# The mask of a tile's scores moved behind the previous tile's output and state on VectorE

**Profiler page.** The page is one execution under the profiler, slowest core; times in us unless marked ns, Lnnn a source line. Parts: engine busy times, 40 slices in busy tenths (PEclk is TensorE's granted clock), DMA queues, the critical chain, the costliest instruction groups (busy, mean ns, idle before and its releaser), DMA issues. The chain is left out here.

```text
span 241.5 us, 6529 instructions
## 1 busy us (share of the span) xinstructions
PE 214.8 (89%) x1962; PEld 161.2 (67%) x1962; DVE 204.0 (84%) x646; ACT 179.7 (74%) x696; POOL 140.9 (58%) x243
## 2 busy tenths in 40 slices
PE   0896897599999999999999999999999999999930
PEld 0893442357677767768876886887687768757920
DVE  1789999987977997885999899989989996965880
ACT  2366866739988688877978799779779977969671
POOL 7344043756667778756667675867575765545430
PEclk9999799979999999999999999999999999999985
DMA  5990000000000000000000002000100100010123
GB/s 116 231 291 7 3 0 0 1 0 4 3 1 4 0 3 0 4 1 3 0 5 0 3 1 48 3 0 3 45 4 0 29 18 4 1 43 3 43 51 91
DMA packets 10199, 6.45 MB, mean 27 GB/s; under 512 B 864, under 2 KB 9856, under 8 KB 10160
## 3 DMA queue, kind: packets, MB, share of 16 engines
q1 hardware_dynamic: 10016, 5.77, 9.8%
q0 software_dynamic: 144, 0.21, 0.4%
HBM read 3.88 MB, written 2.10 MB: 25 GB/s over the span
## 5 line engine op out<-in xcount | busy, mean ns | idle before, releaser
L958 PE MATMUL bank<-x,sg 64*64 64x256 f32 x256 | 35.5, 397 | 0.0
L660 ACT ACTIVATE bank<-bank,rsn 128x512 f32<-128x512 f32 x32 | 21.1, 659 | 18.1 <-PE bank L859 18.1
L958 PE MATMUL bank<-xg,sg 64*64 64x256 f32 x256 | 33.4, 380 | 0.0
L1371 DVE TENSOR_TENSOR x<-bank,wx 128x512 f32<-128x512 f32 x32 | 21.8, 682 | 12.5 <-ACT bank L660 12.0
L946 PE MATMUL pair<-x,turned_bc 64*64 64x256 f32 x224 | 31.2, 398 | 0.0
L425 POOL TENSOR_TENSOR x_lo<-xnT_all,x_hi 128x128 fp32r<-128x128 f32 x32 | 14.8, 462 | 21.1 <-ACT x_hi L575 21.0
L453 POOL TENSOR_TENSOR rb<-mse,halfn 128x2 f32<-128x2 f32 x32 | 25.2, 788 | 2.5
L1054 PE MATMUL bank<-wo_sb,yt 128*128 128x128 f32 x128 | 22.8, 300 | 0.0
L495 POOL TENSOR_TENSOR frs<-fmo,halfn 128x8 f32<-128x8 f32 (+2 forms) x13 | 15.1, 1158 | 13.2 <-DVE fmo L1463 13.2
L649 ACT ACTIVATE junk<-bank 128x64 f32<-128x64 f32 x64 | 13.9, 228 | 11.8 <-DVE bc L1354 9.6
L958 PEld LDWEIGHTS bank<-xg,sg 64*64 64x64 f32 x256 | 18.1, 135 | 6.7 <-issue 0.7
(11 more groups left out here) (193 smaller groups left out, 726.5 us busy)
## 6 DMA issues: line engine op xcount, KB each, us to landing
x_all<-x SPq DMA_DIRECT2D x16, 128.0 KB, 3.9
out<-o_all SPq DMA_DIRECT2D x14, 128.0 KB, 2.4
cm<-consts SPq DMA_DIRECT2D x1, 640.0 KB, 6.2
w_sb<-w_in SPq DMA_DIRECT2D x1, 480.0 KB, 4.2
out<-o_all SPq DMA_DIRECT2D x4, 64.0 KB, 2.1
cm<-consts POOLq DMA_DIRECT2D x1, 128.0 KB, 4.0
wo_sb<-w_out SPq DMA_DIRECT2D x1, 128.0 KB, 4.7
bcb_sb<-bc_bias SPq DMA_DIRECT2D x1, 96.0 KB, 4.3
```

Source lines behind the costliest of these rows:

```text
L660: nc.scalar.activation(x_ps[:], x_ps[:], ACT.Silu, scale=rsn[:, par:par + 1]).then_inc(S["x_silu"], 1)
L958: mm = nc.tensor.matmul(y_ps[par][half(h)], sg[half(h), a, r], rx(x, r)[half(h)], start=start, stop=stop)
L1371: vec.tensor_tensor((x1, xg)[a][:, par].rearrange("p (a e) -> p a e", e=P), x_ps[:].rearrange("p (a e) -> p a e", e=P), wx[:, par, a].unsq ...
```

**Timings so far.**

| what | value |
|---|---|
| median of 3 runs | 243.71 us (243.37 to 243.84) |
| the profiled execution: its time, its span | 243.37 us, 241.5 us |
| PE (TensorE) busy | 214.8 us, 89% |
| DVE (VectorE) busy | 204.0 us, 84% |
| ACT (ScalarE) busy | 179.7 us, 74% |
| POOL (GpSimd) busy | 140.9 us, 58% |
| TensorE's turn of y (L1045) idle until DVE's y, last tile | 0.28 us |
| DVE idle ahead of the mask of tile 4, until ACT's cs_all | 1.04 us |

**Reference program.**

```python
sg = jnp.einsum('bclgn,bcmgrn->bclmgr', Cc, Bgc) * SCALE      # scores of token pairs
y_intra = jnp.einsum('bclmgr,bclmge,bcmgerp->bclgep', sg, dg, xgc) + ...   # dg masks m > l and decays
S = cd * S + s                                                # state, from chunk to chunk
y_inter = SCALE * jnp.einsum('bclgn,bclge,bcgenp->bclgep', Cc, dec_in, Sprev)
y = (y_intra + y_inter).reshape(B, T, D_INNER)
y = _rms(y * jax.nn.silu(z))
return y @ W_out
...
r = jax.nn.sigmoid(xr @ W_r.T)
out = r * (jnp.square(jax.nn.relu(xk @ W_k.T)) @ W_v.T)
```

**Patch.** In the path that is taken, VectorE's mask of tile n is issued after `gated_y` and `state` of tile n-1, and no longer before them. The operations, their data and their semaphores are the same.

```diff
             def step(n, q, general):
-                if within(n) and not general:
-                    mask(n)
                 if within(n - 1):
                     if general:
                         tokens_general(n - 1, (q - 1) % NQ, (q + 1) % 2)
                     gated_y(n - 1, (q - 1) % NQ, (q + 1) % 2, general)
                     if not general and carries(n - 1):
                         state(n - 1, (q - 1) % NQ)
-                if within(n) and general:
+                if within(n):
                     mask(n)
                 ffn(n)
```

**Outcome.** The edit cost 1.3% of the run time.

The kernel after takes 246.49 us (median of 4 runs, 246.12 to 247.05); before, in the same job, 243.54 us. The ratio is 1.0126, with a 95% interval of 1.0097 to 1.0153: 2.95 us slower.

The account below looks back on a forecast made before the run. The prediction took TensorE, busy for 89% of the span, as the bound, with VectorE close behind at 84%. Its terms summed 2.0 + 0.7 - 0.9 - 0.3 = +1.5 us, giving 245.2 us, range 243.8 to 246.4 us.

Parts of the forecast that it names:

- Two terms that were to give 1.2 us back: VectorE's wait for ScalarE's cosine table ahead of tile 4, absorbing some 0.9 us, and the last tile's earlier y, gaining 0.3 us.
- the mask slides by 0.67 us, and the turn needs 0.56 us from its start: Each step: sg comes 0.67 us later behind y and sp; TensorE's turn, when early, starts 0.56 us after sg started.
- the loaded tiles lose nothing: Later tiles, after 5 to 10: the turn comes 1.25 us or more after sg started, so nothing is lost.
- tiles 1, 3 and 4 lose 0.67 us each, 2.0 us together: TensorE's turn in these tiles follows sg directly and should slide by 0.67 us each, 2.0 us together.
- 0.1 us in each of tiles 5 to 10: The turn comes about 1.09 us after sg started and would need 1.23 us: about 0.1 us lost each, 0.7 us together.
- the wait of 1.04 us for the cosine table absorbs 0.9 us: Ahead of tile 4, VectorE's 1.04 us wait for ScalarE's cosine table may absorb some 0.9 us of the early delay.
- the last tile gains 0.3 us from the earlier y: At the last tile, TensorE's turn of y waits for y, finds it earlier and gains 0.3 us.

**Why the prediction was wrong.**

The prediction was 245.2 us with a range of 243.8 to 246.4 us; measured was 246.49 us. It forecast 1.5 us more, and the kernel lost 2.95 us. The direction held, and so did the mechanism of the loss, TensorE's turn waiting for the later mask. Two terms that were to give 1.2 us back gave nothing.

**The main cause.** TensorE's turn of the next tile writes the bank from which VectorE reads the scores, so it waits for the mask. With the mask behind two other VectorE instructions it comes 0.67 us later, and where TensorE was already waiting for it, or came just as it was ready, everything behind the turn slides. Four of the tiles, 1, 3, 4 and 8, took 2.36 us of it. With the turn moved to another bank and its wait for the mask replaced by one for y, which now stands where the mask stood, the late mask kept, the kernel took 242.89 us beside 243.83 us of before (ratio 0.9964, 0.9930 to 0.9997); with the turn in that other bank but the wait for the mask kept, 247.61 us (ratio 1.0142, 1.0104 to 1.0179). So it is this wait, and not that the late mask holds up its own tile's mixing or the next scores.

Why the wait is there at all: the Trainium skill, "PSUM — Partial Sum Buffer", section "PSUM bank collisions raise a hardware error", says that two engines mustn't touch the same bank and quadrant at once, even at different addresses, and that semaphores should guard banks. No run here takes the wait away while the bank is shared. What the runs show is its price.

**Right: the mask slides by 0.67 us, and the turn needs 0.56 us from its start.** Both held in the kernel after: sg starts 0.66 us after y (64.11 to 64.77), and the turn follows sg by 0.55 to 0.59 us in tiles 1 to 11. With the mask only behind y, 0.34 us late, the kernel lost 1.3 us (245.42 us beside 244.16 us), about half.

**Right: the loaded tiles lose nothing.** With the new order in tiles 11 to 31 alone the kernel took 243.97 us beside 244.16 us, ratio 0.9995 (0.9975 to 1.0016). In tile 15 the turn came 1.25 us after the mask started, and a shift of 0.67 us leaves 0.58 us, just what it needs.

**Right in size, but partly misread: tiles 1, 3 and 4 lose 0.67 us each, 2.0 us together.** They lost 0.56, 0.63 and 0.65 us, 1.84 us together, and tile 2 took 0.12 us that had been left out. The four waits for the mask before the change were in tiles 0, 1, 3 and 8 (1.46, 0.53, 0.33 and 0.25 us); the turn of tile 4 had waited for nothing and came, 0.57 us after the mask started, just when it could. What tile 1 lost is uncertain: in the kernel with the new order in tiles 11 to 31 alone, where nothing had changed yet, its turn moved by 0.60 us against that of tile 0.

**Right in sum by luck, wrong in place: 0.1 us in each of tiles 5 to 10.** The sum was to be 0.7 us and came to 0.82 us. Of it, 0.52 us entered in tile 8 alone; tiles 6, 7 and 10 took 0.13, 0.04 and 0.13 us, and tiles 5 and 9 nothing. Ahead of tile 8 VectorE had just done the residual of the first layer, and the turn already stood waiting 0.25 us for the mask before the change (0.92 us after). It belonged with tiles 1, 3 and 4 as the fourth of the waits. With the new order in tiles 1, 3, 4 and 8 alone the kernel took 247.01 us beside 244.16 us, ratio 1.0115 (1.0072 to 1.0159), which can't be told from the whole loss (ratio 1.0126).

**Wrong: the wait of 1.04 us for the cosine table absorbs 0.9 us.** The end of that wait was taken as a fixed point in time. But ScalarE issues that table in the same queue, behind its copies of the turned tiles, so the delay of the turn reached the table as well. The table started at 68.49 us instead of 67.02 us, and VectorE's wait stayed 1.04 us. The Trainium skill, "PSUM — Partial Sum Buffer", section "Engine vs sequencer instructions", has the queues of ScalarE, VectorE and GpSimd as strictly first in, first out; the trace agrees, with a table that slid by 1.47 us behind a turn that slid by 1.49 us.

**Wrong: the last tile gains 0.3 us from the earlier y.** The wait in the profile named y, and it was priced as if nothing else held the turn. TensorE's turn of y also waits for ScalarE's square of the last output, which ends within 0.03 us of y (212.09 and 212.12 us). With y earlier, the turn of y started 0.15 us after the end of that square, as before, and the turns were 2.89 us late at tile 30 and the turn of y of the last tile still 2.89 us (212.24 to 215.13).

Leaving out these two terms, the forecast's own sum is 2.0 + 0.7 = 2.7 us, or 246.4 us, which lies in the interval of the measured loss, 2.4 to 3.7 us. In the profiled executions 0.18 us of the loss stood at tile 0 already, ahead of which nothing was moved. Both terms are read off the timelines; no run isolates either.

**What to carry to other kernels.**

Reordering two instructions on one engine costs nothing where the engine waiting for the later one comes later than the whole shift anyway, and the whole shift where it already waits or comes just in time; so the distance from producer to consumer has to be read for each step and not as a mean or a total. A wait that is to absorb a delay does so only if what ends it isn't itself behind the delay: follow the releaser's own queue back first. And where a wait only guards a shared bank, moving one of the two tiles and dropping the wait can take it off the path, which here was worth as much as the order.

**What the runs showed of the hardware.**

Three VectorE instructions of 0.41 us each start 0.33 to 0.34 us apart when none of them waits (64.11, 64.44, 64.77), so one of them put ahead delays the next by 0.34 us and not by its duration.

From the start of a mask of 0.41 us to the start of a matmul that waits for it, 0.56 to 0.57 us pass in tiles 1, 3, 4 and 8 of all five kernels whose turn waits for the mask in the shared bank. In the kernel with the turn in another bank, waiting for two semaphores of VectorE, the mask's first and then the one of y, it was 0.67 to 0.68 us in tiles 2 to 11. There y had started 0.66 us ahead of the mask in the step of tile 3, so its wait was already met. With the turn in that other bank and only one of the two waits it was 0.56 us, so the 0.11 us come with the second wait; what they are made of is open.
